# Three dense row tiles per expert instead of four, and eighteen extra units instead of twelve

**Profile.** How to read it: one execution, slowest core, us unless ns; L and a number is a source line. 1 busy time by engine, 2 the same in 40 slices (tenths; PEclk the granted TensorE clock), 3 DMA queues, 4 the chain that set the end, 5 groups by cost and what they waited for, 6 DMA issues and landing times. The chain is left out here.

```text
span 889.0 us, 21108 instructions
## 1 busy us (share of the span) xinstructions
PE 820.1 (92%) x8168; PEld 578.5 (65%) x8168; DVE 661.5 (74%) x1288; ACT 621.4 (70%) x1348; POOL 683.8 (77%) x487
## 2 busy tenths in 40 slices
PE   4896999999999999999999989973799999999995
PEld 1452377667767767767767668873366666669994
DVE  3745988988988988988998726888477777764442
ACT  3562588988888888888898766565656566654662
POOL 6105999999999999999999746773778777854741
PEclk9997799999999999999999989985799999999998
DMA  9501000000000000000000005763888788759000
GB/s 269 182 1 36 1 2 2 3 2 2 2 2 2 2 3 2 2 2 2 3 2 2 2 15 177 248 226 125 299 320 303 277 309 301 287 187 374 16 2 1
DMA packets 52277, 88.77 MB, mean 100 GB/s; under 512 B 12910, under 2 KB 43845, under 8 KB 50416
## 3 DMA queue, kind: packets, MB, share of 16 engines
q1 hardware_dynamic: 40386, 62.00, 20.4%
q0 software_dynamic: 9520, 25.20, 7.9%
q10 hardware_dynamic: 2272, 0.24, 0.2%
HBM read 70.39 MB, written 39.34 MB: 123 GB/s over the span
## 5 line engine op out<-in xcount | busy, mean ns | idle before, releaser
L857 POOL TENSOR_TENSOR prob_lo<-prob 128x1024 f16<-128x1024 f32 x218 | 405.9, 1896 | 16.0 <-ACT prob L816 16.0
L876 DVE TENSOR_REDUCE part_max<-x_ps 128x1 f32<-128x512 f32 x512 | 322.0, 681 | 37.9 <-PE x_ps L761 35.9
L816 ACT ACTIVATE prob<-st_ps 128x512 f32<-128x512 f32 x512 | 294.5, 596 | 58.9 <-PE st_ps L746 52.6
L761 PE MATMUL x_ps<-KX,CQ 98*128 98x512 f16 x512 | 201.4, 397 | 3.5 <-DVE part_max L876 2.1
L746 PE MATMUL st_ps<-CQ,KX 99*128 99x512 f16 x512 | 196.6, 386 | 2.6 <-ACT prob L816 1.0
L790 PE MATMUL acc_ps<-VV,prob 128*128 128x65 f16 x1776 | 137.6, 193 | 0.3 <-POOL prob_lo L857 0.3
L790 PE MATMUL acc_ps<-VV,prob_lo 128*128 128x65 f16 x1776 | 137.2, 194 | 0.0
L790 PEld LDWEIGHTS acc_ps<-VV,prob 128*128 128x128 bf16 x1776 | 124.1, 98 | 19.4 <-DVE both L900 5.3
L790 PEld LDWEIGHTS acc_ps<-VV,prob_lo 128*128 128x128 f16 x1776 | 116.5, 98 | 23.1 <-issue 0.8
L761 PEld LDWEIGHTS x_ps<-KX,CQ 98*128 98x128 f16 x512 | 73.8, 144 | 43.2 <-DVE part_max L876 20.7
L1893 PE MATMUL y_ps<-split,act_h 128*128 128x256 f16 x512 | 85.0, 273 | 3.1 <-DVE yo L1769 1.5
(11 more groups left out here) (271 smaller groups left out, 1454.6 us busy)
## 6 DMA issues: line engine op xcount, KB each, us to landing
whole_weights<-in_L_ffn_w SPq DMA_DIRECT2D x16, 1024.0 KB, 8.9
weight_rows<-split SPq DMA_DIRECT2D x8, 2048.0 KB, 12.3
x<-in_L_attn_h_t SPq DMA_DIRECT2D x8, 512.0 KB, 9.0
out<-x SPq DMA_DIRECT2D x4, 1024.0 KB, 5.1
tbuf<-x SPq DMA_DIRECT2D x4, 1024.0 KB, 7.7
token_rows<-hs SPq DMA_DIRECT2D x4, 1024.0 KB, 5.4
tbuf<-spare SPq DMA_DIRECT2D x4, 1024.0 KB, 5.1
mod<-kept_gates SPq DMA_DIRECT2D x1, 2048.0 KB, 7.0
```

The costliest lines, as they stand in the source:

```text
L761: mm(x_ps[i % 3][:], queries_of[:, n % 2, b * P:(b + 1) * P, at_j], KX[0:QROWS, n % KRING, at_f * HALF:(at_f + 1) * HALF], start=True, sto ...
L816: nc.scalar.activation(prob[:, k, f * HALF:(f + 1) * HALF], st_ps[i % 2][:], ACT.Exp).then_inc(exp_done, 1)
L857: nc.gpsimd.tensor_tensor(prob_lo[:, k, :], prob[:, k, :], prob_top[:, k, :], ALU.subtract).then_inc(sub_pool, 1)
L876: nc.vector.tensor_reduce(part_max[:, n % 2, at_j, at_f:at_f + 1], x_ps[((n * ST + j) * 2 + f) % 3][:], AX.X, ALU.max).then_inc(smax_done, 1)
```

**Starting point.**

| what | before |
|---|---|
| median of 3 runs | 889.97 us |
| profiled execution, its time and its span | 890.74 us, 889.0 us |
| granted TensorE clock, mean | 0.952 |
| PE / DVE / ACT / POOL busy | 820.1 / 661.5 / 621.4 / 683.8 us |
| first dense expert's matmuls begin | 627.70 us |
| first extra unit's matmuls begin | 808.74 us |
| software DMA queue (all indirect DMAs) | 25.20 MB |
| other DMA (queue q1) | 62.00 MB |

**Task.**

```python
C = ceil(1.5 * N / E)                     # 768 places per expert, N = 4096, E = 8
chosen_e = argmax(softmax(x @ router_w.T)); pos = rank of the token within its expert
kept = pos < C
h  = gelu(buf[e] @ w1[e] + b1[e])         # 256 -> 1024, exact gelu
eo = h @ w2[e] + b2[e]                    # 1024 -> 256
y  = eo[chosen_e, pos] * chosen_p * kept
out = x + gb * y
```

**Patch.** Two constants differ; every loop, buffer and wait of the expert stage is written in terms of them.

```diff
 BLOCKS = E * ET          # 8 experts x 6 tiles
-FIRST = 4
+FIRST = 3
 LATE = E * (ET - FIRST)
-EXTRA = 12
+EXTRA = 18
```

**After the run.** Change in run time: +2.4%.

The changed kernel takes 910.32 us (908.67 to 911.83, four runs) beside 889.43 us before: ratio 1.0236, 95% interval 1.0205 to 1.0267. It is slower by 21 us. The profiled execution took 909.04 us, its span 907.3 us, 18.3 us over that of before.

What follows compares the result with a forecast made beforehand. TensorE was taken to bound the expert part, with weight traffic limiting dense experts 0 to 5. Savings of 36 us, about what six units add (35.7), plus 2 us waiting gave about 894 us, range 884 to 903.

Steps and rivals of the forecast that it cites:

- -36, +35.7 and +2: Expert part: dense experts save 36 us, six more units add 35.7 us, waiting before the first unit adds 2 us.
- TensorE's balance: Expert part by TensorE alone: eight dense experts give back 43.8 us, six units add 35.7; 8 us faster, near 882.
- Savings of the dense experts: Eight dense experts, held by weight traffic: experts 0 to 5 save 25 us, experts 6 and 7 10.8, 36 in all.
- a period of 17.7 us for experts 0 to 5: Dense experts 0 to 5: about 6.2 MB each, 17.1 us at full DMA share, 18.7 at 331 GB/s; 17.7 taken.
- Experts 6 and 7 "with no new weights behind them": Last two dense experts: with no new weights to load behind them, they save 10.8 us.
- Waiting in the units: Before the first unit: last store and first gather have some 6 us less time, so 2 us of waiting is added.

**Why the prediction was wrong.**

The prediction was 894 us (884 to 903) with slower as the likeliest side; measured were 910.32 us, 2.4% over before. It had the side right, and in outline the cause, weights that don't shrink with the row tiles; it mis-sized two terms, and its reason for the last two experts was wrong. (Its terms, -36, +35.7 and +2, in truth sum to 892; the 894 was rounded up.)

The main cause of the 21 us is weight traffic that grew while the matmul time it must hide behind shrank: the units gather 23.1 MB instead of 8.4, and the loads of an expert, unchanged, must fit beside three tiles. With the units' weight gathers emptied, and the loads of the dense experts cut from 1 MB to 64 KB, the changed kernel took 886.35 us, 0.9968 of before (0.9956 to 0.9981); with the gathers alone emptied, 899.12 us. So by the medians of the runs about 11 us are the gathers (8.7 us in the profiled executions) and 13 us the loads, and without both the change gains a little.

- **TensorE's balance, right for the units and short for the dense experts.** A dense expert at 16.4 us instead of 21.9 and six more units at 5.95 us were to give 8 us. With the traffic taken out, the units took 106.7 us against 107 (18 times the 5.94 us of one unit before), and the dense part 141.9 us against 131.3 (eight times 16.41). The missing 10.6 us lie mostly in the first and third expert, 3.6 and 4.8 us, part of them matmuls at a lower granted clock; before, such stalls were 6.0 us. So without the traffic the change gains 3 us, not 8.
- **Savings of the dense experts, mis-sized: 36 forecast, 26.2 measured.** The prediction divided an expert's bytes by a rate and got a period of 17.7 us for experts 0 to 5 (counted from 0). They saved 20.5 us (137.8 us before, 117.3 after), not 25. What held them was not the average rate: the DMA share was 0.74 to 0.90 in the experts after the first. It was a loop through the one staging buffer, in which an expert's float32 up weights lie until they are split: the next load is issued only when VectorE has emptied it. The slowest load took 14.6 us from issue to landing; it was issued 5.7 us after a 2.1 MB store on the same queue, and the DMA share while it was under way was 0.96. Before, the store's lead was about 10 us in the steady experts and the median landing 9.1 us; now the median is 10.8. That the store ahead is what made the landings long is read from these leads; no run moved the store alone. ScalarE stood at the split for 38.6 us (14.8 before) with the gelus behind it. Loading the up weights one expert earlier, same bytes, gave 902.34 us; in the kernel before, the same edit gave 0.9994 of its time. So of the loads' 13 us, 8 went with the order alone and 5 stayed, by the medians of the runs; by the profiles' dense parts (154.8, 148.7 and 141.9 us) it is 6.1 and 6.8. But the order did more for the waits than these times say: TensorE stood 17.2 us in the dense part, 7.2 us with the early load and 5.7 us with small loads and no gathers. The other 5.3 of the 6.8 us are slower matmuls, 141.5 us busy against 136.2, 2.8 us of it in the first expert, at a granted clock of 0.80 against 0.93.
- **Experts 6 and 7 "with no new weights behind them", wrong: 10.8 forecast, 5.7 measured.** The last expert's up weights are split ahead of expert 6's gelus, so in expert 6 ScalarE still stood 7.9 us at that load, and the expert took 21.07 us. The number of loads issued during an expert doesn't say for whose weights it waits.
- **Waiting in the units, mis-sized: 2 forecast, 9 measured.** The count was right (10 to 12 gathers forecast, 11 made), and the rate was even higher than assumed: at the 421 GB/s of the stretch from 781.9 to 830 us of the profile, a gather of 2.1 MB takes an estimated 5.0 us, not 5.5. But the first gather was issued only 7.6 us before the first unit was due (774.26 and 781.90; before 12.5 us, 796.27 and 808.74), and five gathers, three scatters and the next rows stood in the DMA engines together. TensorE waited 2.2 us for the first weights, then ran at a granted clock of 0.58 for 4 us (mostly the lower of its two levels, 1.2 GHz), then waited 3.2 us behind a scatter that took 24.1 us to land, and ran at a low clock again (0.59 over 4 us). In all TensorE stood 5.4 us in the units and lost 3.6 us more in slower matmuls. Issuing the scatters ahead of three of the gathers let them land in 10 to 12 us and still left 908.63 us; emptying the gathers took all 9 us away. The forecast compared the rate of a gather with the rate of a unit, and priced no first-unit backlog and no clock.

From the issue of the first gather at 774.26 to the landing of that scatter at 804.83 the core moved 392 GB/s x 30.6 us = 12.0 MB; the five gathers issued ahead of the scatter on the software queue are 10.5 MB. With only two gathers ahead, the scatters landed in half the time. The Trainium skill, page DMA: Bandwidth & Descriptors, section "Queues, rings and completion order", says that on each DMA engine the descriptors of a ring are consumed in order. The trace agrees: the scatter landed when about as much had moved as stood ahead of it.

The Trainium skill, same page, section "Specifications", gives 435 GB/s as the ceiling of the path into SBUF; the trace's 421 GB/s over 48 us, at a share of 1.01, stays below it. Single stretches of 4 us read up to 455 GB/s, but at a share of 1.08, which is more than all engines can be busy, so they don't test it.

Still open is what the bytes of the loads cost beside their order. Of the 5 to 7 us that the early load left, most are matmuls at a lower clock and not waits in the profiled executions, and no run shows how that comes about with these bytes or took the stores away.

**What to carry to other kernels.**

When work is moved from a shared pass to units of their own, count what each part carries that doesn't scale: here seven more weight gathers, and the same 4.2 MB per expert in three quarters of the time. A load hidden behind matmuls has a loop (buffer freed, load landed, split, buffer freed), and the loop's length, beside the average rate, says how short the matmuls may become (here the order of the loads alone was worth 8 us of 21); read from the trace how long before its use each load is issued, and what was put on the same queue just ahead of it. A stall that shows at one waiter under a full DMA share can move elsewhere when that waiter is served first, as it did here.

**What the hardware showed that was not expected.**

The stretch of the units' gathers (16 KB rows) ran at 421 GB/s over 48 us, while the dense experts' mix of loads, stores and row gathers moved 360 GB/s at a share of 1.00 in the first expert: a share of one is worth different rates in different mixes, so scaling 290 GB/s by 1/0.80 was close for this mix and low for the gathers. A wait of TensorE of about 2 us ahead of the units was followed by 4 us at a granted clock of 0.58, so it cost nearly twice its length. A gap of 2.4 us in the third expert, in which TensorE waits for VectorE's plan of the units, left the clock at 1.00 in the changed kernel. After the same gap, 2.37 us with the up weights loaded early and 2.39 us with small loads and no gathers, the matmuls ran at the lower level for some 3 us (in the latter run at 0.50 from 681.1 to 683.35 us). So the length of a wait alone didn't say here whether the clock would fall.
